# Graph layer on one core: the last message tile of each batch summed on TensorE, weighted by ScalarE from PSUM, and GpSimd's node work four steps later

## The chip, the core and the metric

The kernel runs on one core of a Trainium2 chip. The core has five engines that each run their own queue in order and meet only at semaphores: TensorE (PE in the profile, its weight loads PEld), VectorE (DVE), ScalarE (ACT), GpSimd (POOL) and SyncE (SP, which here only issues DMAs). The metric is the device time of one execution in microseconds, the median of several runs.

## What is computed

One graph layer over N = 100000 nodes of D = 128 features and E = 50000 edges, sorted by destination:

```python
deg = maximum(zeros(n).at[dst].add(1.0), 1.0)
edge_weight = (deg[src] * deg[dst]) ** (-0.5)
edge_msg = relu(edge_attr @ W1e + b1e) @ W2e + b2e
messages = (x[src] + edge_msg) * edge_weight[:, None]
agg = segment_sum(messages, dst, num_segments=n)
combined = (1.0 + gin_eps) * x + agg
h = relu(combined @ W1n + b1n) @ W2n + b2n
out = h + x
out = out * rsqrt(mean(out * out, axis=-1) + RMS_EPS) * rms_w
result = layernorm(x + out)
```

The change touches the line with `messages` and the share of work in the layer norm.

## The kernel before

The edges are laid out as T = 392 tiles of 128, in 98 batches of TB = 4 tiles. A first stage counts degrees (to about 180 us). The edge stage then runs over the batches, each engine in software-pipelined steps written out one after another:

- GpSimd gathers rows of x for each tile by indirect DMA into the ring `xs` (34 batches deep, `gather`, line 737), and once all 392 are issued it scatters the finished sums, tile by tile, to the aggregate in DRAM (`scatter`, line 761), with a `join` (line 774) after each of 8 groups of tiles.
- PE in step b (`edge_step`, line 1579) makes the first edge product of batch b (line 1586), turns the inputs of b+1 (line 1574), picks the degree counts of two tiles (line 1567), then makes the messages of batch b-1: a bias product over all 512 columns (line 1595) and four tiles with `w2e` (line 1599), into PSUM bank 4 or 5 by turns, and then picks the other two tiles (line 1567 again).
- DVE in step b compares keys for the next picks (line 1284), reads the picked counts (line 1319), adds up the weighted messages of batch b-4 along the sorted edges (`sum_tile`, line 1346) and last adds the gathered rows to the messages of batch b-2 (`messages`, line 1355).
- ACT in step b applies the relu to the product of batch b (`he`, line 910, which waits for PE's line 1586 of the same step), on every second step makes the scales `ds` from the degrees (lines 917, 921), scales the four message tiles of batch b-3 (line 927), and prepares the next batch: far_key (893), eaT (888), picks (899).

PE's bias product of batch b-1 overwrites the bank of batch b-3, so it waits until DVE's `messages` has read that one (`msg_ready`, line 1594).

The node stage follows: 196 steps of 4 tiles of 128 nodes, four steps to a block. Its first products need the aggregate in DRAM, of which SP loads a block once the groups it depends on are joined (`wait_for_groups`, line 674). PE turns and multiplies (lines 1632, 1661, 1670, 1648), ACT copies, applies relu and squares, DVE adds and normalizes. While GpSimd is still scattering, DVE and ACT do all of it: below step MIX_ALONE (132) DVE alone makes z (line 1484), below step END_ALONE (116) DVE applies the layer norm to one tile of a step (line 1502) and ACT to three (line 1001). From those steps on GpSimd scales for z (line 817) and normalizes three tiles (line 835), and ACT one. The step numbers are constants in the code (line 117).

Of the kernel before, what the change touches and what calls it, by code (L numbers as in the profile page):

```python
# [33 lines left out]
def build(nc, x, src, dst, edge_attr, W1n, b1n, W2n, b2n, W1e, b1e, W2e, b2e, gin_eps, rms_w, out):  # L34
# [4 lines left out]
    ALU = mybir.AluOpType  # L39
    ACT = mybir.ActivationFunctionType  # L40

    P = 128
# [7 lines left out]
    TB = 4  # L50
    W = TB * P
# [18 lines left out]
    XS = 34  # L70
# [43 lines left out]
    OUT_LAG = 6  # L114
    OR = 4
    SPLIT = BLOCKS - 4
    MIX_ALONE, END_ALONE = 132, 116
    EARLY, EARLY_FROM, EARLY_EVERY = 0, 392, 1
    assert EARLY_FROM + EARLY * EARLY_EVERY <= T and EARLY <= TG + JOIN_AT
    assert MIX_ALONE <= SPLIT * SPB and END_ALONE <= SPLIT * SPB  # L120
# [6 lines left out]
    with ExitStack() as ctx:  # L127
# [3 lines left out]
        def sem(name):  # L131
            return ctx.enter_context(nc.semaphore(name))
# [5 lines left out]
        ident = sb("ident", [P, P])  # L138
# [7 lines left out]
        w2e = sb("w2e", [D, D])  # L146
# [37 lines left out]
        gidx, far, sca_f, eqn, new, fst, start, left, keep = temps  # L184
# [13 lines left out]
        xs = sb("xs", [P, XS, TB, D])  # L198
# [29 lines left out]
        ds = sb("ds", [P, 2, 2 * TB])  # L228
# [48 lines left out]
        weights = sb("weights", [P, 2, TB, D])  # L277
        he = sb("he", [P, 2, W])
        msg = sb("msg", [P, 2, TB, D])
# [30 lines left out]
        ps = [ctx.enter_context(nc.psum_tensor(f"bank{i}", [P, 512], f32)) for i in range(8)]  # L310
# [56 lines left out]
        h_done = sem("h_done")  # L367
        h_ready = sem("h_ready")
        m_done = sem("m_done")
        msg_ready = sem("msg_ready")  # L370
        weighed = sem("weighed")
        summed = sem("summed")
# [46 lines left out]
        def need(eng, s, value):  # L419

            if isinstance(value, Count):
                assert value.per * value.first + value.base > 0
            if not (isinstance(value, int) and value <= 0):
                eng.wait_ge(s, at(value))
# [421 lines left out]
        def _(act):  # L846
# [55 lines left out]
            def edge_step(b):  # L902
                m, r = b - 3, (b - 3) % 2
                if b < BATCHES:
                    act.wait_ge(h_done, b + 1)
                    need(act, m_done, b - 1)
                    if b == 0:
                        act.wait_ge(digits_ready, 1)
                    for f in range(2):
                        last = act.activation(he[:, b % 2, :].rearrange("p (a f e) -> p f a e", f=2, e=P)[:, f, :, :],  # L910
                                              h_bank(f).rearrange("p (a e) -> p a e", e=P), ACT.Relu, bias=b1e_c[:, 0:1])
                    last.then_inc(h_ready, 1)
                if 0 <= m < BATCHES and r == 0:
                    q = m // 2
                    act.wait_ge(deg_ready, q + 1)
                    need(act, ds_ready, q)
                    act.activation(root[:, :], deg[:, m % DR:m % DR + 2, :].rearrange("p b j -> p (b j)"), ACT.Sqrt
                                   ).then_inc(root_ready, 1)
                    act.wait_ge(root_ready, q + 1)
                    need(act, weighed, m - 2)  # L920
                    act.activation(ds[:, q % 2, :], root[:, :], ACT.Copy, scale=eps_inv[:, 0:1]).then_inc(ds_ready, 1)
                if 0 <= m < BATCHES:
                    act.wait_ge(msg_ready, m + 1)
                    act.wait_ge(ds_ready, m // 2 + 1)
                    need(act, summed, (m - 1) * TB)
                    for j in range(TB):
                        last = act.activation(weights[:, r, j, :], msg[:, r, j, :], ACT.Copy,  # L927
                                              scale=ds[:, m // 2 % 2, r * TB + j:r * TB + j + 1])
                    last.then_inc(weighed, 1)
                if b + 1 < BATCHES:  # L930
                    square_last(b + 1)
                    take_inputs(b + 1, b + 1)
                    pick_last(b + 1)
                if b - JOIN_STEP in END_BATCH:
                    s = END_BATCH.index(b - JOIN_STEP)
                    if s == G - 1:
                        for q in range(PAIRS - ACT_SPILLS, PAIRS):
                            act.wait_ge(summed, (q + 1) * 2 * TB)
                            need(act, spilled[q % 2], 16 * (q // 2))
                            act.dma_start(spill_d[:, q * 2 * TB:(q + 1) * 2 * TB, :], sums[:, q % SUMP, :, :]  # L940
                                          ).then_inc(spilled[q % 2], 16)
                    act.wait_ge(tails_summed, s + 1)
                    act.activation(joined[:, s, :], ps[3][:, 0:D], ACT.Copy).then_inc(joined_ready, 1)
# [69 lines left out]
        def _(dve):  # L1013
# [336 lines left out]
            def messages(b):  # L1350
                s = b % 2
                dve.wait_ge(xs_in[b % XS], (b // XS + 1) * 16 * TB)
                dve.wait_ge(m_done, b + 1)
                need(dve, weighed, b - 1)
                dve.tensor_tensor(msg[:, s, :, :].rearrange("p j d -> p (j d)"), ps[4 + s][:, :],  # L1355
                                  xs[:, b % XS, :, :].rearrange("p j d -> p (j d)"), ALU.add).then_inc(msg_ready, 1)

            for b in range(BATCHES + 4):
                picking, found, mixed, adding = b + 1 < BATCHES, 0 <= b - 1 < BATCHES, 0 <= b - 2 < BATCHES, b >= 4
# [162 lines left out]
        def _(pe):  # L1522
# [56 lines left out]
            def edge_step(b, u):  # L1579
                s, r = u % 2, (u - 1) % 2  # L1580
                if live(b, BATCHES):
                    pe.wait_ge(eaT_ready, at(b + 1))
                    need(pe, h_ready, b)
                    need(pe, joined_ready, groups_by(b - 1 - JOIN_STEP))
                    for f in range(2):
                        last = pe.matmul(h_bank(f), w1e[f * ED:(f + 1) * ED, :], eaT[f * ED:(f + 1) * ED, s, :],
                                         start=True, stop=True)
                    last.then_inc(h_done, 1)
                if live(b + 1, BATCHES):
                    turn_inputs(b + 1, u + 1)  # L1590
                if live(b, BATCHES):
                    pick_counts(b, s, 0)
                if live(b - 1, BATCHES):
                    need(pe, msg_ready, b - 2)
                    pe.matmul(ps[4 + r][:, :], ones_b[:, :], bias[:, 0, :, :].rearrange("p j d -> p (j d)"),
                              start=True, stop=False)
                    pe.wait_ge(h_ready, at(b))
                    for j in range(TB):
                        last = pe.matmul(ps[4 + r][:, j * P:(j + 1) * P], he[:, r, j * P:(j + 1) * P], w2e[:, :],
                                         start=False, stop=j == TB - 1)  # L1600
                    last.then_inc(m_done, 1)
                if b - JOIN_STEP in END_BATCH[:G - 1]:
                    join_tails(END_BATCH.index(b - JOIN_STEP), b)
                if live(b, BATCHES):
                    pick_counts(b, s, 1)
# [91 lines left out]
```

## Time and profile before

| | us |
|---|---|
| median of 3 runs | 1274.73 |
| lowest, highest | 1272.25, 1275.76 |
| the profiled execution | 1275.69 |
| its span, first to last instruction | 1273.9 |
| DVE, ACT, PE, POOL busy over the span | 1215.2, 1148.9, 1104.9, 998.1 |

In rows of a timeline stand the start in us, the duration in us, engine, line, operation, out<-in with shapes, the count of merged instructions, and in brackets the idle time before it with what ended it. A row of a stage gives its bounds and length, then the busy us of PE, of PE's weight loads, of DVE, ACT and POOL (each with its count of instructions), TensorE's granted clock as a share of 2.4 GHz, the share of DMA and GB/s. A row of a group of instructions gives its count, then busy us and mean ns, then the idle time before it and what ended that. Two instructions of one engine overlap in part: what one costs is the distance from its start to the next one's, which can be shorter than its duration.

### The profile page before, as it was taken

What the parts mean: (1) busy time and instruction counts of PE and PEld (TensorE: products, weight loads), DVE (VectorE), ACT (ScalarE), POOL (GpSimd) and SP (SyncE); (2) the same over time, 40 slices, a digit from 0 to 9 for tenths busy, and PEclk for the clock granted to TensorE, in tenths of its full rate; (3) what the DMA queues carried; (4) which work ended last, traced back from release to release, by engine and by line L of the source; (5) the groups of instructions that cost most, each with busy time, mean ns of one, the idle gap of its engine ahead of it and who ended that gap; (6) DMA issues with size and microseconds to landing.
All of it is one profiled execution on the core that took longest, in us unless ns stands there. A gap on an engine that the chain in (4) does not pass through costs nothing. (4 is left out here: it accounts for less than half of the span.)

```text
span 1273.9 us, 31103 instructions
## 1 busy us (share of the span) xinstructions
PE 1104.9 (87%) x7488; PEld 826.9 (65%) x7600; DVE 1215.2 (95%) x4672; ACT 1148.9 (90%) x3932; POOL 998.1 (78%) x1302
## 2 busy tenths in 40 slices
PE   6898998999989999997988888788887889899992
PEld 3353567777777777775766666566565666677771
DVE  8999978999999999995999999999999999999998
ACT  7686958888989898986899999999999999999997
POOL 7787777777777777577777776777777777999997
PEclk9999999999999999998999999999999999999997
DMA  4799997666565566787668888877888776777654
GB/s 110 264 382 347 393 381 267 183 180 186 185 179 184 175 180 183 229 317 277 245 218 304 300 322 294 301 293 272 314 277 307 291 257 217 277 265 273 268 220 193
DMA packets 87739, 328.37 MB, mean 258 GB/s; under 512 B 24920, under 2 KB 28164, under 8 KB 63120
## 3 DMA queue, kind: packets, MB, share of 16 engines
q1 hardware_dynamic: 55848, 255.49, 54.4%
q0 software_dynamic: 30016, 69.49, 17.6%
q10 hardware_dynamic: 1704, 1.59, 0.4%
q8 instruction: 49, 0.80, 0.3%
q14 instruction: 122, 1.00, 0.2%
HBM read 180.18 MB, written 153.95 MB: 262 GB/s over the span
## 5 line engine op out<-in xcount | busy, mean ns | idle before, releaser
L743 POOL DMA_INDIRECT xs<-in_x,src_x x392 | 402.3, 1026 | 119.4 <-issue 118.1
L769 POOL DMA_INDIRECT agg_scratch<-staged,sca_i x384 | 381.0, 992 | 124.5 <-issue 114.9
L1670 PE MATMUL bank<-cT,w1n 128*128 128x512 f32 x392 | 214.3, 629 | 70.2 <-ACT cT L972 70.2
L1648 PEld LDWEIGHTS bank<-w2n,hn 128*128 128x128 f32 x1568 | 206.8, 193 | 70.6 <-issue 64.7
L990 ACT ACTIVATE squares<-res 128x128 f32<-128x128 f32 x784 | 247.6, 387 | 0.2 <-DVE res L1433 0.2
L1648 PE MATMUL bank<-w2n,hn 128*128 128x128 f32 x1568 | 207.7, 276 | 3.9 <-ACT hn L977 0.4
L1001 ACT ACTIVATE on<-z,offset,rstd 128x128 f32<-128x128 f32 x438 | 204.5, 566 | 0.5 <-DVE offset L1399 0.4
L990 ACT ACTIVATION_READ_ACCUMULATOR squares<-res 128x1 f32 x784 | 203.3, 281 | 0.0
L1567 PE MATMUL bank<-digits,picks 128*128 128x221 f16 x1568 | 186.1, 261 | 2.2 <-DVE digits L1307 2.2
L1319 DVE SCALAR_TENSOR_TENSOR picked<-iota_x,src_top,bank 128x221 f16<-128x221 f16 x392 | 171.1, 438 | 3.6 <-PE bank L1567 3.5
L1459 DVE BATCH_NORM_STATS2 stats<-z 128x6 f32<-128x128 f32 x784 | 168.8, 275 | 0.0
L1530 PE MATMUL bank<-oh_hi,steps 128*128 128x392 f16 x784 | 142.6, 334 | 24.4 <-DVE oh_hi L1251 15.4
L1433 DVE TENSOR_TENSOR res<-bank,xn 128x512 f32<-128x512 f32 x196 | 133.8, 683 | 30.9 <-PE bank L1648 19.8
L1567 PEld LDWEIGHTS bank<-digits,picks 128*128 128x128 f16 x1568 | 153.6, 99 | 5.8 <-issue 2.8
L870 ACT ACTIVATE steps<-iota_h,dst_step 128x256 f16<-128x256 f16 x294 | 126.6, 498 | 29.8 <-PE bank L1530 24.8
L977 ACT ACTIVATE hn<-bank,b1n_c 128x512 f32<-128x512 f32 x196 | 148.7, 759 | 3.6 <-PE bank L1670 3.6
L1484 DVE SCALAR_TENSOR_TENSOR z<-xn,rms,bank 128x128 f32<-128x128 f32 x528 | 143.9, 332 | 0.1
L1346 DVE SCALAR_TENSOR_TENSOR sums<-sums,cont,weights 128x128 f32<-128x128 f32 x392 | 136.3, 348 | 2.2
L1451 DVE TENSOR_TENSOR bank<-res,bank 128x512 f32<-128x512 f32 x196 | 133.7, 682 | 0.1
L927 ACT ACTIVATE weights<-msg,ds 128x128 f32<-128x128 f32 x392 | 125.0, 392 | 9.0 <-DVE msg L1355 3.9
L972 ACT ACTIVATE cT<-bank 128x512 f32<-128x512 f32 x196 | 129.7, 662 | 3.6 <-PE bank L1661 3.6
L1530 PEld LDWEIGHTS bank<-oh_hi,steps 128*128 128x128 f16 x784 | 70.3, 98 | 95.8 <-DVE oh_hi L1251 31.1
(190 smaller groups left out, 2156.1 us busy)
## 6 DMA issues: line engine op xcount, KB each, us to landing
agg_scratch<-zeros SPq DMA_DIRECT2D x48, 1024.0 KB
xn<-in_x SPq DMA_DIRECT2D x48, 1024.0 KB
out<-on SPq DMA_DIRECT2D x48, 1024.0 KB, 4.6
ag<-agg_scratch SPq DMA_DIRECT2D x47, 1024.0 KB, 6.7
staged<-sums_scratch POOLq DMA_DIRECT2D x28, 896.0 KB, 8.5
sums_scratch<-sums SPq DMA_DIRECT2D x47, 512.0 KB
highq<-src_key_scratch SPq DMA_DIRECT2D x49, 256.0 KB, 3.7
ea<-in_edge_attr SPq DMA_DIRECT2D x45, 256.0 KB
```

The source lines that it names most:

```text
L743: pool.indirect_dma_start(out=xs[:, b % XS, j, :], out_offset=None, in_=x, in_offset=bass.IndirectOffsetOnAxis(ap=src_x[:, t:t + 1], axis= ...
L769: pool.indirect_dma_start(out=agg_rows, out_offset=bass.IndirectOffsetOnAxis(ap=sca_i[:, t:t + 1], axis=0), in_=staged[:, k % STAGES, j, : ...
L977: act.activation(hn[:, s, :], ps[2 + s][:, :], ACT.Relu, bias=b1n_c[:, 0:1]).then_inc(hn_ready, 1)
L990: last = act.activation(squares[:, j, :], res[:, s, j, :], ACT.Square, accum_out=ssq[:, v // SPB, s * TB + j:s * TB + j + 1])
L1001: last = act.activation(on[:, o, h + j, :], z[:, v, j, :], ACT.Identity, bias=offset[:, v // SPB, h + j:h + j + 1], scale=rstd[:, v // SPB ...
L1319: return dve.scalar_tensor_tensor(picked[:, b % 2, j, :], iota_x[:, :], src_top[:, b * TB + j:b * TB + j + 1], count_bank(b, j), ALU.is_eq ...
L1459: last = dve.bn_stats(stats[:, (v // SPB) % 2, (v % SPB) * TB + j, :], z[:, v, j, :])
L1484: last = dve.scalar_tensor_tensor(z[:, v, j, :], xn[:, xsl, h + j, :], rms[:, v % 4, j:j + 1], ps[7][:, j * D:(j + 1) * D], ALU.mult, ALU.add)
L1530: last = pe.matmul(ps[half][:, 0:HIGH], steps[:, s, j, half * P:(half + 1) * P], oh_hi[:, s, j, :], start=first, stop=end)
L1567: last = pe.matmul(count_bank(b, tile), picks[:, s, c, tile * P:(tile + 1) * P], digits[:, c, :], start=c == 0, stop=c == KCH - 1)
L1648: last = pe.matmul(ps[4 + s][:, j * P:(j + 1) * P], hn[:, s, j * P:(j + 1) * P], w2n[:, :], start=False, stop=j == TB - 1)
L1670: pe.matmul(ps[2 + s][:, :], w1n[:, :], cT[:, s, :], start=True, stop=True).then_inc(hn_done, 1)
```

## The change

A message tile is the sum of an edge product in PSUM and the gathered row of x. For the last of the four tiles of each batch this sum is now made by PE: one more product, the identity times the gathered rows, accumulates onto the bank. DVE's `messages` covers three tiles (384 columns) instead of four. ACT scales the last tile first and reads it from the bank instead of from `msg`, and signals it with a new semaphore, `last_weighed`. PE waits for that semaphore before its bias product writes the bank again, and for the gathered rows ahead of the identity product. The two constants for GpSimd's share of the node stage go from 132 and 116 to 136 and 120.

```diff
-    MIX_ALONE, END_ALONE = 132, 116
+    MIX_ALONE, END_ALONE = 136, 120
...
+        last_weighed = sem("last_weighed")
...
                     need(act, summed, (m - 1) * TB)
-                    for j in range(TB):
+                    act.activation(weights[:, r, TB - 1, :], ps[4 + r][:, (TB - 1) * P:W], ACT.Copy,
+                                   scale=ds[:, m // 2 % 2, r * TB + TB - 1:r * TB + TB]).then_inc(last_weighed, 1)
+                    for j in range(TB - 1):
                         last = act.activation(weights[:, r, j, :], msg[:, r, j, :], ACT.Copy,
                                               scale=ds[:, m // 2 % 2, r * TB + j:r * TB + j + 1])
                     last.then_inc(weighed, 1)
...
-                dve.tensor_tensor(msg[:, s, :, :].rearrange("p j d -> p (j d)"), ps[4 + s][:, :],
-                                  xs[:, b % XS, :, :].rearrange("p j d -> p (j d)"), ALU.add).then_inc(msg_ready, 1)
+                dve.tensor_tensor(msg[:, s, 0:TB - 1, :].rearrange("p j d -> p (j d)"), ps[4 + s][:, 0:(TB - 1) * P],
+                                  xs[:, b % XS, 0:TB - 1, :].rearrange("p j d -> p (j d)"), ALU.add).then_inc(msg_ready, 1)
...
                     need(pe, msg_ready, b - 2)
+                    need(pe, last_weighed, b - 2)
                     pe.matmul(ps[4 + r][:, :], ones_b[:, :], bias[:, 0, :, :].rearrange("p j d -> p (j d)"),
                               start=True, stop=False)
                     pe.wait_ge(h_ready, at(b))
                     for j in range(TB):
-                        last = pe.matmul(ps[4 + r][:, j * P:(j + 1) * P], he[:, r, j * P:(j + 1) * P], w2e[:, :],
-                                         start=False, stop=j == TB - 1)
-                    last.then_inc(m_done, 1)
+                        pe.matmul(ps[4 + r][:, j * P:(j + 1) * P], he[:, r, j * P:(j + 1) * P], w2e[:, :],
+                                  start=False, stop=False)
+                    pe.wait_ge(xs_in[(b - 1) % XS], ((b - 1) // XS + 1) * 16 * TB)
+                    pe.matmul(ps[4 + r][:, (TB - 1) * P:W], ident[:, :], xs[:, (b - 1) % XS, TB - 1, :],
+                              start=False, stop=True).then_inc(m_done, 1)
```

## Rows read from the trace of the kernel before

**Rows 1.** Busy time by stage: the edge stage, then the node stage without GpSimd.

```profile
200.00:574.00 374.00, 339.42 (x2810) 282.85 (x2854) 372.37 (x1553) 337.32 (x926) 278.71 (x293) 1.00 0.64 200
650.00:1071.00 421.00, 355.13 (x2147) 261.68 (x2184) 405.13 (x1531) 415.01 (x1636) 318.96 (x327) 1.00 0.79 287
```

**Rows 2.** Timeline of PE over two batches in the middle of the edge stage.

```profile
401.95 0.70 PE L1586 MATMUL bank<-eaT,w1e 64*128 64x256 f32 x4
...
406.26 0.70 PE L1586 MATMUL bank<-eaT,w1e 64*128 64x256 f32 x4 [0.58 <-ACT eaT L888]
...
407.94 0.38 PE L1595 MATMUL bank<-bias,ones_b 128*128 128x512 bf16 x1
408.16 1.05 PE L1599 MATMUL bank<-w2e,he 128*128 128x128 f32 x8
409.05 0.94 PE L1567 MATMUL bank<-digits,picks 128*128 128x221 f16 x8
409.94 0.70 PE L1586 MATMUL bank<-eaT,w1e 64*128 64x256 f32 x4
```

**Rows 3.** Timeline of PE: batch 5, and the first product of batch 97.

```profile
197.67 0.94 PE L1567 MATMUL bank<-digits,picks 128*128 128x221 f16 x8
198.54 0.70 PE L1586 MATMUL bank<-eaT,w1e 64*128 64x256 f32 x4
...
574.08 0.70 PE L1586 MATMUL bank<-eaT,w1e 64*128 64x256 f32 x4
```

**Rows 4.** Timeline of ACT over the same two batches as rows 2.

```profile
402.70 0.84 ACT L910 ACTIVATE he<-bank,b1e_c 128x256 f32<-128x256 f32 x2 [0.28 <-PE bank L1586]
...
404.05 1.28 ACT L927 ACTIVATE weights<-msg,ds 128x128 f32<-128x128 f32 x4
...
407.01 0.84 ACT L910 ACTIVATE he<-bank,b1e_c 128x256 f32<-128x256 f32 x2 [0.28 <-PE bank L1586]
407.74 1.27 ACT L927 ACTIVATE weights<-msg,ds 128x128 f32<-128x128 f32 x4
```

**Rows 5.** Timeline of DVE: a message addition and the instruction after it.

```profile
402.87 0.69 DVE L1355 TENSOR_TENSOR msg<-bank,xs 128x512 f32<-128x512 f32 x1
403.47 0.35 DVE L1284 TENSOR_SCALAR picks<-highq,key_no 128x512 f16<-128x512 f16 x1
```

**Rows 6.** Groups of DVE's instructions by line and shape, 200 to 572 us.

```profile
L1346 DVE SCALAR_TENSOR_TENSOR sums<-sums,cont,weights 128x128 f32<-128x128 f32 x364 | 126.4, 347 | 1.6
```

**Rows 7.** Groups of ACT's instructions by line and shape, 200 to 572 us.

```profile
L927 ACT ACTIVATE weights<-msg,ds 128x128 f32<-128x128 f32 x365 | 116.4, 392 | 5.2 <-ACT ds L921 0.7 <-DVE msg L1355 0.2
...
L943 ACT ACTIVATE joined<-bank 128x128 f32<-128x128 f32 x7 | 1.8, 257 | 0.0
```

**Rows 8.** Timeline of PE's weight loads: the bias product's, after DVE's message.

```profile
403.61 0.10 PEld L1595 LDWEIGHTS bank<-bias,ones_b 128*128 128x128 bf16 x1
```

**Rows 9.** Groups of GpSimd's instructions by line: the gathers.

```profile
L743 POOL DMA_INDIRECT xs<-in_x,src_x x392 | 402.3, 1026 | 119.4 <-issue 118.1 <-DVE msg L1355 1.2
```

**Rows 10.** Timeline of GpSimd: join of the first group; first node work.

```profile
573.26 1.61 POOL L782 DMA_INDIRECT agg_scratch<-joined,fin_i  x1 [0.30 <-issue]
...
1075.94 5.52 POOL L835 TENSOR_SCALAR on<-z,neg_mean,rstd 128x128 f32<-128x128 f32 x12
```

**Rows 11.** Timeline of PE: the first product of the node stage with the aggregate.

```profile
587.96 1.06 PE L1661 MATMUL bank<-ident,ag 128*128 128x128 f32 x4
```

**Rows 12.** Timeline of ACT: the layer norm's application in steps 114, 115, 116 and 120.

```profile
1063.92 1.41 ACT L1001 ACTIVATE on<-z,offset,rstd 128x128 f32<-128x128 f32 x3
...
1067.48 1.42 ACT L1001 ACTIVATE on<-z,offset,rstd 128x128 f32<-128x128 f32 x3
...
1071.23 0.65 ACT L1001 ACTIVATE on<-z,offset,rstd 128x128 f32<-128x128 f32 x1
...
1084.89 0.48 ACT L1001 ACTIVATE on<-z,offset,rstd 128x128 f32<-128x128 f32 x1
```

**Rows 13.** Timeline of SP's queue: the first loads of the aggregate.

```profile
579.98 3.06 SPq L681 DMA_DIRECT2D ag<-agg_scratch  x4
```

## Prediction

> **What bounds the kernel now.** I first read the busy time by stage, since the share over the whole span mixes an edge stage with a node stage. From 200 to 574 us DVE is busy 372.4 of 374.0 us while PE, ACT and GpSimd are not full; from 650 to 1071 us ACT carries 415.0 of 421.0 us [rows 1]. So the edge stage is set by DVE and the later node stage by ACT, and the change lies in the first of them. Then I read the timelines of DVE, PE and ACT over the same two batches, to see the period and who releases whom. PE starts the first product of one batch (line 1586) at 401.95 and of the next at 406.26 us [rows 2]; over 92 batches, from 198.54 to 574.08 us, the mean is 375.54/92 = 4.08 us [rows 3].
>
> Close behind DVE runs a second loop that the busy shares hide. PE's line 1586 of batch b starts at 406.26 us after an idle 0.58 us that ended with an ACT result (eaT) [rows 2]; that result is ACT's last but one of the step before. ACT in turn starts "he" at 407.01, 0.75 us after that product started, and its four weights at 407.74 [rows 4]. PE and ACT hand work to each other once per batch, with only some tenths of slack. Whether the change lengthens this loop past 4.08 us is the question.
>
> **DVE's part.** The message addition of 512 columns holds DVE from 402.87 to 403.47, 0.60 us [rows 5]. Its row lasts 0.69, but the next instruction starts inside it, so 0.60 is what it costs. It loses a quarter of its columns. If all its time scaled, that is 0.15 us; by the slope between 512 columns (0.69) and DVE's tiles of 128 columns in line 1346 (mean 0.347 [rows 6]) it is 0.34/3 = 0.11. I take 0.13 between them. So DVE would need about 4.08 - 0.13 = 3.95 us per batch.
>
> **PE's part.** One product with the identity, of the same form as line 1599's tiles (128x128, f32, not a transpose): four of those take 408.16 to 409.05 = 0.89 us, so 0.22 us each [rows 2]. The gathered rows are there long before (34 batches of buffers), so the new wait for them costs nothing but its own handling; likewise the order of the four tiles is as before.
>
> **The new wait.** PE may write bank 4+r for batch b-1 only after ACT has read the last tile of batch b-3 from the same bank. The code decides where this falls: ACT's step b first does "he" of batch b, which waits for PE's line 1586 of step b, then on every second step root and ds, and only then the weights of batch b-3. So PE's step b waits, in its middle, for an ACT instruction that could not start before PE's own beginning of that step. Before, PE waited there for DVE alone. Behind the waiting bias product are queued: the message tiles, the second half of the picks (for which DVE waits), and the next batch's line 1586, for which ACT waits. The loop is thus closed inside one step, and its length is a sum of rows:
>
> - line 1586 starts, to ACT's he: 0.75 [rows 2, 4]
> - he: 407.01 to 407.74 = 0.73; on a step with root and ds, 402.70 to 404.05 = 1.35 [rows 4]
> - ACT's first weight, now the tile from the bank: 0.39 by the mean of that line's tiles today; a plain copy of 128 columns from a bank took 0.257 [rows 7]. I take 0.39, since function and per-row scale are the same and only the source differs
> - release of PE: 0.05 (DVE's message ended at 402.87 + 0.69 = 403.56, the weight load of the bias product started at 403.61) [rows 5, 8]
> - bias product 407.94 to 408.16 = 0.22, four tiles 0.89, identity 0.22 [rows 2]
> - second half of the picks, to the next line 1586 where nothing else held it: 197.67 to 198.54 = 0.87 [rows 3].
>
> The sum is 4.12 us without ds and 4.74 with it; they alternate, so 4.43 on average, against 4.08 today. A second way to the same figure: PE by itself reaches the bias product 407.94 - 406.26 = 1.68 us into its step [rows 2], and would be released at 0.75 + 0.73 + 0.39 + 0.05 = 1.92 or at 2.54, so it waits 0.24 or 0.86. DVE's 3.95 lies below 4.12, so DVE ceases to be the bound and its saving is lost. Over 92 batches: 92 x (4.43 - 4.08) = +32 us.
>
> The Trainium skill (Perfetto Trace Analysis, Optimizing Scalar/DVE Operations) puts ScalarE's per-instruction access overhead at about 93 ns on SBUF and 51 on PSUM. By that, an estimate, the first tile would take 0.35 instead of 0.39 and the sum would be 92 x 0.04 = 4 us smaller. The copy from a bank at 0.257 agrees in sign [rows 7]; no row shows the scaled form.
>
> Ends of this term: with the first tile at 0.26 the loop is 4.30, so +20 us. The two added waits of PE may each cost a release of 0.05, so 4.53 and +41 us. At seven group ends PE's product of the tails, hidden behind DVE today, comes onto the path: 7 x 0.22 = 1.5 us (0 to 1.5).
>
> **Node stage and the steps of GpSimd.** GpSimd's scatters don't depend on the speed of the edge stage as long as gathers stay its limit, and they stay it: (402.3 + 119.4)/98 = 5.3 us for the four of a batch [rows 9], more than 4.43. So it still comes free at 1075.94 us [rows 10]. The node stage starts when the last sums are there (line 1661 at 587.96 [rows 11]); a later edge end moves it one for one. ACT reached step 116 at 1071.23, 4.7 us before GpSimd [rows 10, 12]; now it will reach it some 33 us after that, and GpSimd waits. Moving GpSimd to steps 120 and 136 gives it away for four steps more. ACT alone takes 1067.48 - 1063.92 = 3.56 us per step; the four steps 116 to 119 took 1084.89 - 1071.23 = 13.66, or 3.42 each, with a catching-up GpSimd [rows 12]: +0.6 us. Upper end: ACT's two extra applications per step, 1.42 for three against 0.65 for one [rows 12], 4 x 0.77 = +3 us. Lower end: GpSimd is no longer late, so what it lost by coming 4.7 us late goes: -4 us. I take 0. DMAs of loads and stores hang on the node steps and shift with them.
>
> **Sum.** The profiled execution took 1275.69 us (span 1273.9), 1.0 above the median of 1274.73. The terms are differences, so I set them against the median: 1274.7 + 32 + 1.5 + 0 = 1308 us. Low end 1274.7 + 20 - 4 = 1291; high end 1274.7 + 41 + 1.5 + 3 = 1320.
>
> **Rivals.**
> 1. *DVE stays the bound and the edge stage gets shorter.* This decides if ACT's read is done before PE wants the bank, that is, if the wait falls on an ACT step earlier than I read in the code. Then the old PE-ACT loop holds: 409.94 would follow 406.26 by 3.68 and 406.26 follows 401.95 by 4.31, mean 4.0 [rows 2], so at most 92 x 0.08 = 7 us. But the node stage also needs the aggregate of the first group: GpSimd issues that join from 573.26 to 574.87 and SP's first loads of it went at 579.98 [rows 10, 13]; they can't go more than 5.1 us sooner. Time 1274.7 - 5 = 1270. For it: ACT has 10% free in this stage [rows 1]. Against it: the order of ACT's instructions, "he" ahead of the weights in both steps shown [rows 4]. The Trainium skill (Perfetto Trace Analysis, Identifying the Most-Contended Engine) judges room on TensorE by weight-load occupancy instead of matmul occupancy; here that is 282.9 of 374.0 us, which would leave PE a quarter free and speak for this rival. Chance 0.06.
> 2. *The loss fits in the slack.* If root and ds didn't lie on the loop, it would be 4.12, and 3.99 with a tile of 0.26: about as long as today's 4.08, 1271 to 1278 us. Against it: they stand ahead of the weights in ACT's order [rows 4]. Chance 0.04.
> 3. *Milder loss*, 1279 to 1291, if both read and releases are quicker than any row and GpSimd's punctual start pays: 0.05. *Larger loss*, above 1320, if PE's gaps bring its clock down from the 1.00 (2.4 GHz) granted in this stage now [rows 1]: 0.04.
>
> **How the numbers follow.** Forecast 1308, chance 0.81 within 1291 to 1320, which is the range; the rest is rivals 1 to 3. About 0.3% (3.8 us) is what a measurement can tell from no change. Slower by more: 0.81 + 0.05 + 0.04 = 0.90; within: 0.04; faster: 0.06.
>
> **What would show it.** In the changed profile: line 1586 of successive batches alternates about 4.1 and 4.7 us apart; the bias product (line 1595) or its weight load waits for ACT's weights on nearly every batch; DVE, full today, idles some 0.4 us per batch, released by PE; the node stage's first line 1661 comes near 621 us; GpSimd sits idle for some 30 us after its last join near 1075. Wrong would be a DVE still 99% busy in the edge stage, or a period below 4.08 us.

## The result and the profile after

| | before | after |
|---|---|---|
| median, us | 1275.24 (4 runs) | 1310.97 (4 runs) |
| lowest, highest | 1272.25, 1277.3 | 1310.08, 1316.13 |
| ratio | | 1.0287, 95% interval 1.0263 to 1.0312 |
| span of the profiled execution | 1273.9 | 1314.3 |

The kernel became 36 us slower, 2.9%. The profiled execution of after is the longest of its four (1316.13; the other three lie between 1310.08 and 1311.75), so its trace shows some 5 us that the median doesn't have. Lines of after stand a few numbers lower in the code than before: 1355 became 1358 (messages), 1586 is 1589, 1595 is 1599, 1599 is 1603, 1661 is 1667; the identity product is line 1606, ACT's tile from the bank 927, its three others 930.

The stages first, as in [rows 1]: bounds and length, then busy us of PE, weight loads, DVE, ACT, POOL.

```profile
200.00:574.00 374.00, 327.29 (x2707) 270.29 (x2747) 331.97 (x1405) 300.28 (x833) 279.69 (x289) 1.00 0.56 178
650.00:1071.00 421.00, 355.21 (x2165) 263.54 (x2201) 403.28 (x1519) 406.83 (x1608) 315.83 (x325) 1.00 0.77 279
```

No engine is full in the edge stage any more. DVE fell from 372.4 to 332.0 of 374 us, and PE and ACT fell as well: nothing took DVE's place as the busy one, a wait did. The node stage is unchanged in kind. TensorE's granted clock stayed at 1.00 in both.

The timeline of PE over two batches shows the new period (compare [rows 2]).

```profile
400.79 0.70 PE L1589 MATMUL bank<-eaT,w1e 64*128 64x256 f32 x4
...
402.79 0.38 PE L1599 MATMUL bank<-bias,ones_b 128*128 128x512 bf16 x1
403.00 1.05 PE L1603 MATMUL bank<-w2e,he 128*128 128x128 f32 x8
403.89 0.39 PE L1606 MATMUL bank<-xs,ident 128*128 128x128 f32 x2
404.11 0.94 PE L1570 MATMUL bank<-digits,picks 128*128 128x221 f16 x8
404.98 0.70 PE L1589 MATMUL bank<-eaT,w1e 64*128 64x256 f32 x4
...
407.81 1.05 PE L1603 MATMUL bank<-w2e,he 128*128 128x128 f32 x8 [0.98 <-ACT weights L927]
...
409.79 0.70 PE L1589 MATMUL bank<-eaT,w1e 64*128 64x256 f32 x4
```

Line 1589 comes 4.19 us after the last one, then 4.81. In the longer batch 0.98 us pass before line 1603; the bias product's own record is missing there, and since it holds the queue for 0.21 us (402.79 to 403.00) in the other batch, PE stood idle some 0.77 us for ACT's tile from the bank. The weight load of the bias product, in the shorter batch:

```profile
402.75 0.10 PEld L1599 LDWEIGHTS bank<-bias,ones_b 128*128 128x128 bf16 x1 [0.37 <-issue]
```

ACT over the same time (compare [rows 4]):

```profile
401.54 0.84 ACT L911 ACTIVATE he<-bank,b1e_c 128x256 f32<-128x256 f32 x2 [0.82 <-PE bank L1589]
402.27 0.37 ACT L927 ACTIVATE weights<-bank,ds 128x128 f32<-128x128 f32 x1
402.52 0.98 ACT L930 ACTIVATE weights<-msg,ds 128x128 f32<-128x128 f32 x3
...
405.73 0.84 ACT L911 ACTIVATE he<-bank,b1e_c 128x256 f32<-128x256 f32 x2 [0.82 <-PE bank L1589]
406.46 0.21 ACT L918 ACTIVATE root<-deg 128x8 f32<-128x8 f32 x1
...
407.08 0.37 ACT L927 ACTIVATE weights<-bank,ds 128x128 f32<-128x128 f32 x1
```

ACT's he waits for PE (0.82 us idle, against 0.28 before), the tile from the bank follows he, and PE's bias product follows the tile: 402.27 + 0.37 = 402.64, then 402.79. The waits from 200 to 600 us say how regular that is (engine, line, what it waited for: us in total, times, the longest):

```profile
ACT he L911 <- PE bank L1589: 72.7, 88, 0.9
PEld bank L1599 <- issue: 60.6, 88, 1.3
PE bank L1603 <- ACT weights L927: 43.8, 44, 1.3
DVE picks L1287 <- PE bank L1570: 36.6, 45, 1.1
```

88 batches lie in that stretch. ACT waits for PE in each, PE for ACT visibly in every second, and DVE, which was busy for 372.4 of 374 us before, waits for PE's picks on every second batch. (The weight load of the bias product also waits in each of them; its wait is put down to "issue", so the view doesn't name the releaser.)

What follows the edge stage: the first product with the aggregate, and GpSimd's joins and first node work.

```profile
626.32 1.06 PE L1667 MATMUL bank<-ident,ag 128*128 128x128 f32 x4
```

```profile
579.46 1.60 POOL L783 DMA_INDIRECT agg_scratch<-joined,fin_i  x1 [0.38 <-issue]
...
1081.38 1.59 POOL L783 DMA_INDIRECT agg_scratch<-joined,fin_i  x1 [2.08 <-issue]
1117.10 5.20 POOL L836 TENSOR_SCALAR on<-z,neg_mean,rstd 128x128 f32<-128x128 f32 x12 [34.13 <-DVE on L1505]
```

The node stage starts 626.32 - 587.96 = 38.4 us later than [rows 11], where 621 had been forecast, and GpSimd, free at about 1083 us, sits idle 34.13 us until DVE reaches its step.

### The profile page after: what moved, and what is told of

It reads as the page before. It is cut to its first block and busy times, and to the rows that moved or that the text cites. A ratio compares the mean times of both kernels' runs of the same rounds, so it can differ in the third digit from the quotient of the medians.

```text
span 1314.3 us, 31582 instructions
## 1 busy us (share of the span) xinstructions
PE 1126.2 (86%) x7684; PEld 842.9 (64%) x7796; DVE 1207.5 (92%) x4688; ACT 1147.5 (87%) x3940; POOL 994.6 (76%) x1274
## 5 line engine op out<-in xcount | busy, mean ns | idle before, releaser
L744 POOL DMA_INDIRECT xs<-in_x,src_x x392 | 408.5, 1042 | 119.3 <-issue 115.4
L993 ACT ACTIVATE squares<-res 128x128 f32<-128x128 f32 x784 | 250.4, 401 | 0.2 <-DVE res L1436 0.2
L1004 ACT ACTIVATE on<-z,offset,rstd 128x128 f32<-128x128 f32 x446 | 210.4, 580 | 0.4 <-DVE offset L1402 0.4
L993 ACT ACTIVATION_READ_ACCUMULATOR squares<-res 128x1 f32 x784 | 208.4, 295 | 0.0
L911 ACT ACTIVATE he<-bank,b1e_c 128x256 f32<-128x256 f32 x196 | 82.3, 471 | 87.0 <-PE bank L1589 81.1
L980 ACT ACTIVATE hn<-bank,b1n_c 128x512 f32<-128x512 f32 x196 | 151.5, 773 | 3.4 <-PE bank L1676 3.4
L1287 DVE TENSOR_SCALAR picks<-highq,key_no 128x512 f16<-128x512 f16 x294 | 104.5, 357 | 49.7 <-PE bank L1570 43.7
L1487 DVE SCALAR_TENSOR_TENSOR z<-xn,rms,bank 128x128 f32<-128x128 f32 x544 | 148.3, 332 | 0.1
L1603 PE MATMUL bank<-w2e,he 128*128 128x128 f32 x784 | 103.1, 274 | 49.4 <-ACT weights L927 48.1
L975 ACT ACTIVATE cT<-bank 128x512 f32<-128x512 f32 x196 | 132.4, 676 | 3.6 <-PE bank L1667 3.6
```

Source lines behind the costliest of these rows:

```text
L744: pool.indirect_dma_start(out=xs[:, b % XS, j, :], out_offset=None, in_=x, in_offset=bass.IndirectOffsetOnAxis(ap=src_x[:, t:t + 1], axis= ...
L980: act.activation(hn[:, s, :], ps[2 + s][:, :], ACT.Relu, bias=b1n_c[:, 0:1]).then_inc(hn_ready, 1)
L993: last = act.activation(squares[:, j, :], res[:, s, j, :], ACT.Square, accum_out=ssq[:, v // SPB, s * TB + j:s * TB + j + 1])
L1004: last = act.activation(on[:, o, h + j, :], z[:, v, j, :], ACT.Identity, bias=offset[:, v // SPB, h + j:h + j + 1], scale=rstd[:, v // SPB ...
L1487: last = dve.scalar_tensor_tensor(z[:, v, j, :], xn[:, xsl, h + j, :], rms[:, v % 4, j:j + 1], ps[7][:, j * D:(j + 1) * D], ALU.mult, ALU.add)
```

## The experiments

Line numbers in what follows are those of each run's own kernel, so the same line of code can stand a few numbers apart from run to run. Where a mean period is given, it is the distance of PE's first edge product (line 1589 in the kernel after) of batch 5 from that of batch 97, divided by 92: 4.08 us before, 4.52 after.

### Everything but the wait

```diff
-                    need(pe, last_weighed, b - 2)
...
-                    act.activation(weights[:, r, TB - 1, :], ps[4 + r][:, (TB - 1) * P:W], ACT.Copy,
+                    act.activation(weights[:, r, TB - 1, :], msg[:, r, TB - 2, :], ACT.Copy,
```

> The changed kernel without PE's wait for ACT: ACT takes its fourth tile from the third message tile in SBUF instead of the bank, so the sum of each batch's last tile is left out of the result; PE's product with the identity, DVE's 384 columns and the GpSimd steps stay. Theory (the wait closes a PE-ACT loop): with the wait gone the edge stage falls back to the old loop, about 4.0 us per batch, a little under the 4.08 of before; the node stage starts at most 5 us sooner than before, so 1268 to 1274 us. Rival (PE's extra product, or two readers of one bank, is the cost): the edge stage stays near 4.5 us per batch and the time near 1311.

Measured: 1278.85 us, ratio to before 1.0022 (1.0006 to 1.0038). PE's timeline:

```profile
399.90 0.70 PE L1589 MATMUL bank<-eaT,w1e 64*128 64x256 f32 x4
...
404.22 0.70 PE L1589 MATMUL bank<-eaT,w1e 64*128 64x256 f32 x4 [0.36 <-ACT eaT L889]
...
408.10 0.70 PE L1589 MATMUL bank<-eaT,w1e 64*128 64x256 f32 x4
```

The wait accounts for 1310.97 - 1278.85 = 32 of the 36 us. But the gain that the theory promised without it (1268 to 1274) didn't come either: the time lies 4 us above before, not below. The steps are 4.32 and 3.88 us, mean 4.10, and the mean over 92 batches 4.16. In the longer step PE still waits for eaT as before (4.31 there [rows 2]); the shorter one, 3.68 before, has become PE's own queue, filled by the identity product. The two kinds of step have different limits, and neither is DVE: its message addition costs 0.47 instead of 0.60 us where nothing holds up the next instruction (403.51 to 403.98 here), and that shortens no step.

### The wait alone

```diff
                     for j in range(TB):
                         last = act.activation(weights[:, r, j, :], msg[:, r, j, :], ACT.Copy,
                                               scale=ds[:, m // 2 % 2, r * TB + j:r * TB + j + 1])
+                        if j == 0:
+                            last.then_inc(last_weighed, 1)
                     last.then_inc(weighed, 1)
...
                     need(pe, msg_ready, b - 2)
+                    need(pe, last_weighed, b - 2)
```

> The kernel before with the wait alone: ACT signals after the first of its four tiles, still read from SBUF, and PE's bias product waits for that signal; nothing else changes. Theory: the loop is that of the changed kernel (4.19 and 4.81 us in its trace) less the identity product's 0.22: 3.97 and 4.59, mean 4.28, against 4.08: 92 x 0.20 = +18 us, 1293. Steps below DVE's 4.08 may be held by it, so up to 1297. Rival (the wait is served inside PE's slack and only the extra product costs): 1275.

Measured: 1291.27 us, ratio 1.0111 (1.0081 to 1.0141). PE's timeline in that kernel, where the bias product is line 1599 too:

```profile
401.71 1.05 PE L1603 MATMUL bank<-w2e,he 128*128 128x128 f32 x8 [1.01 <-ACT weights L928]
...
403.47 0.70 PE L1589 MATMUL bank<-eaT,w1e 64*128 64x256 f32 x4
...
405.49 0.38 PE L1599 MATMUL bank<-bias,ones_b 128*128 128x512 bf16 x1 [0.17 <-ACT weights L928]
...
407.46 0.70 PE L1589 MATMUL bank<-eaT,w1e 64*128 64x256 f32 x4
...
412.08 0.70 PE L1589 MATMUL bank<-eaT,w1e 64*128 64x256 f32 x4
```

Steps of 3.99 and 4.62 us where 3.97 and 4.59 were expected: one semaphore wait, with no work added, makes the loop. ACT reads no bank for its tile here, so a bank with two readers isn't needed for it either. The mean is 4.35, since each of the seven group ends adds some 0.46 us. The edge stage is longer by 92 x 0.26 = 24 us and the node stage starts at 612.11, 24.2 later; the time grew by only 16, because GpSimd, 4.7 us late at its first step before [rows 10, 12], is now on time (198.5 us from ACT's step 116 to the end of the span, against 202.7); the rest went in the node stage between and in what one execution differs from another.

The wait alone costs 16 us, the identity product and the rest of the change without the wait 4, and both together 36. The parts don't add up because the identity product, 0.22 us, lies inside the loop as soon as there is one: 92 x 0.22 = 20 us on top of the 16.

### Root and ds out of the loop

The block that makes root and ds, unchanged, moves ahead of he in ACT's step:

```diff
+                if 0 <= m < BATCHES and r == 0:
...
+                    act.activation(ds[:, q % 2, :], root[:, :], ACT.Copy, scale=eps_inv[:, 0:1]).then_inc(ds_ready, 1)
                 if b < BATCHES:
                     act.wait_ge(h_done, b + 1)
...
                     last.then_inc(h_ready, 1)
-                if 0 <= m < BATCHES and r == 0:
...
-                    act.activation(ds[:, q % 2, :], root[:, :], ACT.Copy, scale=eps_inv[:, 0:1]).then_inc(ds_ready, 1)
```

> The changed kernel with ACT's root and ds moved ahead of he in the step, so that they no longer stand between PE's first product and the weight of the bank's tile; all else as changed. Theory: every step takes the length without ds, 4.19 us instead of the mean of 4.50: 92 x 0.31 = 28 us less, 1283. Rival (root and ds lie beside the loop): 1311.

Measured: 1281.88 us, ratio to before 1.0052 (1.0035 to 1.0068): 29 less than after, 28 expected.

```profile
401.13 0.70 PE L1589 MATMUL bank<-eaT,w1e 64*128 64x256 f32 x4
...
405.32 0.70 PE L1589 MATMUL bank<-eaT,w1e 64*128 64x256 f32 x4
...
409.51 0.70 PE L1589 MATMUL bank<-eaT,w1e 64*128 64x256 f32 x4
```

Every step is 4.19 us now but for the seven group ends (4.43). Two small ACT instructions of 0.21 and 0.30 us, on every second batch, cost 29 us because of where they stood in ACT's queue.

### The bank's tile ahead of he

The block that makes root and ds and, behind it, ACT's tile from the bank both move ahead of he; the three other tiles stay:

```diff
+                if 0 <= m < BATCHES and r == 0:
...
+                    act.activation(ds[:, q % 2, :], root[:, :], ACT.Copy, scale=eps_inv[:, 0:1]).then_inc(ds_ready, 1)
+                if 0 <= m < BATCHES:
+                    act.wait_ge(msg_ready, m + 1)
+                    act.wait_ge(ds_ready, m // 2 + 1)
+                    need(act, summed, (m - 1) * TB)
+                    act.activation(weights[:, r, TB - 1, :], ps[4 + r][:, (TB - 1) * P:W], ACT.Copy,
+                                   scale=ds[:, m // 2 % 2, r * TB + TB - 1:r * TB + TB]).then_inc(last_weighed, 1)
                 if b < BATCHES:
                     act.wait_ge(h_done, b + 1)
...
                 if 0 <= m < BATCHES:
                     for j in range(TB - 1):
```

> The changed kernel with root, ds and the weight of the bank's tile all ahead of he in ACT's step: the wait of PE stays, but ACT no longer needs PE's product of the same step to serve it. Theory: the loop is open, and DVE's 3.95 us or PE's own 3.9 set the batch; edge stage 8 to 12 us shorter than before, of which the group's join on GpSimd lets 3 to 8 through: 1266 to 1272 us. Rival (he now stands behind ACT's wait for DVE's message, so a new DVE-ACT-PE loop takes its place): above 4.2 us per batch, 1285 or more.

Measured: 1285.57 us, ratio to before 1.007 (1.0048 to 1.0091). 1266 to 1272 was expected. The time is that of the rival, yet not by its mechanism: ACT's tile does wait for DVE's message (72 times between 200 and 560 us, 26.7 us in all), but the mean period is 3.94 us, most steps 3.88, PE's own queue, and the edge stage is over early. It is lost at the next stage.

```profile
593.36 1.09 PE L1668 MATMUL bank<-ident,ag 128*128 128x128 f32 x4 [23.94 <-DMA ag<-agg_scratch]
```

```profile
586.13 1.61 POOL L783 DMA_INDIRECT agg_scratch<-joined,fin_i  x1 [0.30 <-issue]
...
1095.92 1.59 POOL L783 DMA_INDIRECT agg_scratch<-joined,fin_i  x1 [4.86 <-issue]
```

PE starts the last product of the edge stage at 568.63 and then stands 23.94 us for the aggregate, which waits for GpSimd's join of the first group. TensorE's granted clock, 1.00 up to 560 us, was 0.50 (1.2 GHz) while PE stood (570 to 590 us), 0.59 in the ten us after and 1.00 from 600 us; before, it dipped at the seam as well, to 0.65 from 580 to 590 and 0.83 from 590 to 600. The join comes at 586.13 where it came at 573.26 before [rows 10], and GpSimd starts its node work 21 us later than before (1096.99). So the loop is open, as the theory had it, and GpSimd's join is the gate behind it, but the gate let nothing through: GpSimd itself became slower, which the theory hadn't. Its gathers between 200 and 500 us (count, then busy us and mean ns):

```profile
L744 POOL DMA_INDIRECT xs<-in_x,src_x x232 | 230.6, 994 | 70.7 <-issue 65.5 <-DVE msg L1359 5.2
```

Before, the mean was 955 ns in the same stretch.

### GpSimd's steps, each way

First the old steps in the kernel after:

```diff
-    MIX_ALONE, END_ALONE = 136, 120
+    MIX_ALONE, END_ALONE = 132, 116
```

> The changed kernel with GpSimd's steps back at 132 and 116. Theory (GpSimd waits some 34 us for its step anyway, so taking it in four steps earlier is a small gain at the end of the wait): from ACT's step 116 to the end 198.5 us, as in the run with the wait alone, where GpSimd was also on time at these steps, instead of 201.7: 3 us less than the changed kernel, 1308. Rival (the constants carry a good part of the loss): 1300 or less. Rival (no effect): 1311.

Measured: 1308.38 us, ratio to before 1.0267 (1.0236 to 1.0297); 2.6 below after, and the two ratios' intervals overlap, so the times alone don't show it. Then the new steps in the kernel before:

```diff
-    MIX_ALONE, END_ALONE = 132, 116
+    MIX_ALONE, END_ALONE = 136, 120
```

> The kernel before with GpSimd's steps at 136 and 120 alone. GpSimd came 4.7 us late at step 116 before; now ACT and DVE do four steps more alone and GpSimd is on time. Theory: 201.7 us from step 116 to the end instead of 202.7, as in the three runs with these steps: 1 us less than before, 1274, no change that can be measured. Rival (four steps alone cost their full 3 us): 1278.

Measured: 1273.79 us, ratio 0.9997 (0.9982 to 1.0011): no difference. From ACT's step 116 to the end of the span it takes 202.7 us before, 201.6 here, 201.7 after and 198.4 with the old steps in the kernel after. So by this stretch of the traces, one execution each, the steps cost 3 us where GpSimd is waiting for them, and nothing where it comes late. The run with the wait alone, on time with the old steps, agrees with 198.5.

### GpSimd on time, and then sooner

The kernel with the bank's tile first, once with later steps and once also with the first reloads of the sums issued earlier:

```diff
-    MIX_ALONE, END_ALONE = 136, 120
+    MIX_ALONE, END_ALONE = 140, 124
```

> The kernel with root, ds and the bank's tile ahead of he, with GpSimd's steps at 140 and 124. In that kernel GpSimd came free at 1097 us, 26 us after ACT's step 116, and DVE then stood for 9.6 and 6.5 us at two steps. Theory (GpSimd, slower by 12 us over the gathers, is now what ends last): with steps 140 and 124 it is on time, 204 us from step 116 to the end instead of 213.5: 1276. The node stage still starts near 593, when the first group is joined. Rival (GpSimd's lateness is not what costs): 1285.

Measured: 1278.87 us, ratio to before 1.0038 (1.0021 to 1.0054), where 1276 was expected. Step 116 to the end takes 205.3 us instead of 213.5, so that part was GpSimd's lateness; the node stage starts at 593.20.

```diff
-                if t == EARLY_FROM - 1:
+                if t == EARLY_FROM - 1 - 12:
                     for k in range(STAGES - 1):
                         reload(k)
```

> The kernel of the run before this one with the first two reloads of the sums issued twelve gathers earlier (t = 379 instead of 391), so that GpSimd's first scatter does not stand 8 to 10 us for them. Theory: the first join, the start of the node stage and GpSimd's end all come 8 us earlier: node stage from 585 us, time 1268, under the 1274.8 of the kernel before. Rival (the node stage then waits for the last sums instead, or the loads of the aggregate take longer): 1274 or more.

Measured: 1271.59 us, ratio to before 0.9978 (0.996 to 0.9996), where 1268 was expected. PE and GpSimd at the seam:

```profile
584.55 1.09 PE L1668 MATMUL bank<-ident,ag 128*128 128x128 f32 x4 [15.29 <-DMA ag<-agg_scratch]
```

```profile
577.88 1.61 POOL L783 DMA_INDIRECT agg_scratch<-joined,fin_i  x1 [0.30 <-issue]
```

Join and node stage moved by 8.6 us, and the time by 7. Of all kernels here this is the fastest by its median, 3 us below before and barely clear of no change, and PE still stands 15 us for GpSimd at the seam.

### The earlier reloads in the kernel before

The last edit by itself in the kernel before.

> The kernel before with the first two reloads issued twelve gathers earlier and nothing else. Theory: GpSimd comes free 8 us sooner, near 1068 us, so on time at step 116; the node stage still starts when the last sums are there, near 588 us. From step 116 to the end 198.5 us instead of 202.7: 4 us less than before, 1270 to 1271. Then the order with the bank's tile first adds nothing to it that can be measured. Rival (the gain of that run came from the shorter edge stage, not from GpSimd's wait): 1274 to 1275 here.

Measured: 1272.58 us, ratio 0.9985 (0.9972 to 0.9998): half of what was expected. The first join came 5.3 us sooner (567.92), but GpSimd's first node work no sooner than before (1077.69), because its joins stood idle longer. From 520 to 1080 us, the joins of this run and then of the kernel before (after the mean stands the idle time before the group, then what ended it):

```profile
L782 POOL DMA_INDIRECT agg_scratch<-joined,fin_i x8 | 12.8, 1597 | 26.7 <-issue 14.0 <-DMA agg_scratch<-staged,sca_i 12.6
```

```profile
L782 POOL DMA_INDIRECT agg_scratch<-joined,fin_i x8 | 12.8, 1597 | 16.4 <-DMA agg_scratch<-staged,sca_i 8.2 <-DVE rstd L1395 5.1 <-issue 3.1
```

26.7 us instead of 16.4. Of the 26.7, 12.6 are waits for scatters to land, and for 14.0 the view names no releaser; why they grew wasn't looked into. So the theory's mechanism didn't come about: from step 116 to the end it takes 204.8 us, where 198.5 was expected and 202.7 was measured before, and where the 2 us of the median come from is open. Against this kernel, the one with the bank's tile first is not measurably faster (1271.59 against 1272.58, intervals that overlap): the shorter edge stage is worth nothing that can be shown as long as GpSimd gates the seam.

### What slows the gathers

The kernel with the bank's tile first and steps 140 and 124, with DVE's addition over four tiles again:

```diff
-                dve.tensor_tensor(msg[:, s, 0:TB - 1, :].rearrange("p j d -> p (j d)"), ps[4 + s][:, 0:(TB - 1) * P],
-                                  xs[:, b % XS, 0:TB - 1, :].rearrange("p j d -> p (j d)"), ALU.add).then_inc(msg_ready, 1)
+                dve.tensor_tensor(msg[:, s, :, :].rearrange("p j d -> p (j d)"), ps[4 + s][:, :],
+                                  xs[:, b % XS, :, :].rearrange("p j d -> p (j d)"), ALU.add).then_inc(msg_ready, 1)
```

> The kernel with the bank's tile first and GpSimd's steps at 140 and 124, with DVE's message addition back at 512 columns (its fourth tile is used by nobody). It asks what slows GpSimd's gathers from 0.954 to 1.00 us each. Theory (they get in step with DVE's batch: 13 gathers of 1.257 us fill four batches of 4.08, but 3 of 1.30 fill one of 3.9): DVE's batch is 4.08 again, the gathers 0.955 to 0.965, the first join near 574, the node stage from 588 us. Time 1275 to 1278. Rival (PE's reading of gathered rows or ACT's new order slows them): gathers near 1.00, join near 586, as in the run without this edit.

Measured: 1277.08 us, ratio to before 1.0015 (0.9997 to 1.0032). The mean period is 4.09 us and the gathers, from 200 to 500 us, are back:

```profile
L744 POOL DMA_INDIRECT xs<-in_x,src_x x238 | 227.4, 955 | 72.5 <-issue 71.0 <-DVE msg L1359 1.5
```

The first join comes at 573.95. PE still reads the gathered rows and ACT's order is still the new one, so neither slows the gathers by itself. What the edit changed is the length of one DVE instruction and, through it, that of the batch. The shorter instruction by itself isn't enough: it is in the kernel with another source and in the one with root and ds out of the loop as well, whose batches take 4.16 to 4.2 us, and the gathers take 0.963 us in both.

The single gathers show more than their mean. In the kernel with the bank's tile first they come in two lengths; GpSimd first, then DVE's reads of the picked counts (line 1323) over the same time:

```profile
400.21 1.05 POOL L744 DMA_INDIRECT xs<-in_x,src_x  x1 [0.30 <-DVE msg L1359]
401.56 0.96 POOL L744 DMA_INDIRECT xs<-in_x,src_x  x1 [0.31 <-issue]
...
404.10 1.04 POOL L744 DMA_INDIRECT xs<-in_x,src_x  x1 [0.30 <-issue]
```

```profile
400.35 0.44 DVE L1323 SCALAR_TENSOR_TENSOR picked<-iota_x,src_top,bank 128x221 f16<-128x221 f16 x1
...
402.26 0.44 DVE L1323 SCALAR_TENSOR_TENSOR picked<-iota_x,src_top,bank 128x221 f16<-128x221 f16 x1
...
404.24 0.44 DVE L1323 SCALAR_TENSOR_TENSOR picked<-iota_x,src_top,bank 128x221 f16<-128x221 f16 x1
```

The long ones are those behind whose start, by 0.14 us here, one of these reads begins. Of the gathers that the timelines list singly from 200 to 500 us, this read begins 0.10 to 0.20 us after the start of 87 in this kernel, and all 87 take 1.00 us or more; of the other 144, six do. In the kernel before no gather falls so, and all 238 are short (mean 0.954). Over all twelve traces it is 388 of 388, and 76 of the other 2434. So the gathers are slow where the two engines fall into step: three of them, from 400.21 to 404.10, take as long as one batch, 3.89 us from the read at 400.35 to that at 404.24, and so meet the same reads in the next batch again.

## Why the prediction was right, point by point

**DVE stops being the bound: right.** Its message addition costs 0.13 us less, as taken, and DVE idles in every second batch.

**The loop: right in mechanism and nearly in size.** Forecast 4.12 and 4.74 us, measured 4.19 and 4.81. Two terms were off. From the end of ACT's tile to the bias product it took 0.15 us (402.64 to 402.79) and not 0.05, and the tile from the bank took 0.37, not 0.39. The forecast's 0.05 ran to the weight load of the bias product [rows 5, 8], and its next term began at the product itself, so the step between them was left out: now the load comes 0.11 us after the tile (402.75) and the product 0.04 after the load. The upper end of the forecast had 0.05 for each of PE's two added waits. The 0.10 came, but all of it ahead of the bias product: the wait for the gathered rows, ahead of the identity product, shows no cost (0.89 us from the tiles to the identity product and 0.22 from there to the picks, as forecast). Whether the other added wait costs it, or a release by ACT instead of DVE, isn't shown. The mean over 92 batches is 4.52 against 4.43 + 0.02 for the group ends, so the edge stage grew by 40 us instead of 33.5. The wait alone, the wait taken away, and the loop without root and ds gave steps that fit this account: 3.99 and 4.62 us, 4.32 and 3.88, and 4.19 throughout.

**The group ends: right in size, misread before.** The forecast called PE's product of the tails hidden behind DVE. In the trace of before each of the seven group ends makes its step 0.77 us longer (5.08 instead of 4.31 at six, 4.45 instead of 3.68 at one), and PE waits there for ACT's copy of that product (200 to 600 us):

```profile
PE bank L1586 <- ACT joined L943: 6.3, 7, 1.1
```

After the change each adds 0.24 us (5.05 instead of 4.81, and 4.43 instead of 4.19), which is the 0.22 that was forecast.

**The tile's source.** In the trace of after ACT's tile from PSUM has a mean of 368 ns and the three from SBUF 397 (lines 927 and 930, 200 to 590 us): 29 ns less; from start to start it is 0.25 or 0.27 us against 0.29. The Trainium skill (Perfetto Trace Analysis, Optimizing Scalar/DVE Operations) gives 93 and 51 ns, 42 apart, as engine-busy times, and says that the profiled latency is about twice such a time. The sign agrees. The 20 to 40 ns from start to start come near the 42; the 29 by the durations is well below twice that.

**GpSimd: right in effect, wrong in detail.** It was to come free at 1075.94 unchanged; its last join went at 1081.38. Its gathers took 0.973 us instead of 0.955, and the first join was 6.2 us late; part of that is this execution, since the kernel with the old steps, whose edge stage is the same, has its first join at 576.71 and its last at 1076.78. Nobody waited for it, so it cost nothing in this kernel. In the kernel with the bank's tile first the same effect made GpSimd 21 us late, and there it was waited for.

**The node stage: taken as 0, measured +2 in the trace, and less by the median.** In the profiled executions the time grew by 40.4 us (1275.69 to 1316.13) and the start of the node stage by 38.4. The +2 is +3 ahead of ACT's step 116 and -1 behind it. The -1 is made of the two terms that the forecast weighed: GpSimd is no longer late (-4.1, as in the run with the wait alone), and four more steps alone cost 3.3 (against the run with the old steps). The +3 is no term of the forecast: from step 0 to step 116 the twelve traces here take between 420 and 429 us, after 429.0, before 425.9, the kernel with the old steps 423.2, so it can be this execution. The median grew by 35.7, less than the start of the node stage in the trace; where the other three executions saved those us no trace shows.

So the edge term was too small by 7 us in the trace, and what the node stage does from one execution to the next is of the same size. That the range held is the mechanism's doing; that the forecast of 1308 stands only 3 us from 1310.97 is in part luck.

**The first rival was mis-sized.** Without the wait the time was to be 1270, from a mean of 4.0 us per batch; it was 1278.85, with 4.16. The mean of the old loop, 4.0, left out two things. The steps are held by different limits, 4.31 by eaT in the one and PE's queue in the other, and the identity product lengthens the second from 3.68 to 3.88: mean 4.10. The seven group ends, 0.77 us each, add 0.06: 4.16. With ACT's order as it is the change gained nothing even with the wait gone (1278.85 against 1274.84). With the wait taken away the weight loads are busy for 296.7 of 370 us, 80%, while PE's queue alone sets every second step. The Trainium skill (Perfetto Trace Analysis, Identifying the Most-Contended Engine) names the most contended engine by the busy share; DVE's is the highest here, 354.0 of 370 us, and sets neither kind of step.

## What to carry to other kernels

Before work is moved off a full engine, follow the buffer that the new reader holds: who must release it, and what that engine does first in the same step. If the releaser's step begins by waiting for the engine that will wait for it, the loop closes inside one step, and its length is the sum of everything queued in between, however idle both engines look. The order of a queue can be worth more than the work on it: two instructions of half a microsecond together, moved ahead, gave back 29 us here.

A stage made shorter gains only up to the next gate. Look for it ahead of the edit: here it was the join of one group on GpSimd, some microseconds behind the end of the stage.

## What the runs showed of the hardware that was not expected

GpSimd's indirect gathers depend on the rhythm of DVE, although neither waits for the other by a semaphore most of the time. With the same short message addition on DVE they take 0.994 us each where the batch is 3.94 us, 0.963 where it is 4.16 and 0.973 where it is 4.52 (after); with the long addition 0.955 where it is 4.08 and 0.962 where it is 4.35 (the wait alone). The gathers do not simply get slower as the batch gets shorter: a batch of 4.08 us is the best of these and 3.94 the worst. What changes is how many gathers are hit, that is, have DVE's read of the picked counts begin 0.10 to 0.20 us after their start: those took about 1.05 us, most others about 0.95. With 0.30 us between gathers, 13 of 1.257 us fill four batches of 4.08, and there none is hit; three gathers of which one is hit take some 3.87, about the short batch of 3.88. It matters which instruction begins there. With the read elsewhere, DVE's reciprocal of the degrees began at that distance 33 times over the twelve traces, and all 33 gathers were long; the addition of a weighted tile (`sum_tile`) and the key comparison for the picks began there 611 times, and one of those gathers was long. Why the read and the reciprocal go with a longer gather isn't shown, and no run moved one of them by itself.
